# A recommendation tower: ten tables looked up on TensorE instead of eight, sixteen gathered, and the loop unrolled

## The edit

The kernel is written anew around the same stages, without loops. Two more tables (one of 1,250 rows, one of 1,000) move from the gathered set to the looked-up one, so GpSimd issues 16 indirect DMAs for each tile instead of 18, and reads the indices where they lie, in the tile that holds all of them. Each group of four gathered rows has its own wait for its buffer. The look-ups take one pair of samples (256 columns) at a time, one pair ahead, from a ring of 12 chunks of the 0/1 matrix. The 128 products of a tile are issued in quarters of 32 with look-ups, turns and layers between them. Packing goes tile by tile, in 18 DMAs each. The copies into embT move to ScalarE. The rows of W1 are put in the order of z on the host.

```diff
-LOOKED_UP = (8, 12, 17, 19, 20, 22, 24, 26)
+LOOKED_UP = (2, 8, 12, 17, 19, 20, 22, 24, 26, 1)
...
+SLOT_FEATURE = [0] + GATHERED + list(LOOKED_UP)
+QUARTERS = 4
+RING = 12
+BLOCK = P // BLOCKS
...
-        ids_now = [sb(f"ids_now{p}", [P, NUM_TABLES], I32) for p in range(2)]
-        onehot = [sb(f"onehot{b}", [P, HALF_CHUNKS, WIDE], F32R) for b in range(2)]
+        onehot = sb("onehot", [P, RING, PAIR], F32R)
-        gram = sb("gram", [P, F, PAIR])
+        gram = [sb(f"gram{p}", [BLOCKS * QUAD, F, BLOCK]) for p in range(2)]
...
+        JOBS = [(0, PAIR)] * LAST + [(0, P), (P, P)]
+        def pack(engine, t, packs, packed):
+            p = t % 2
+            for (f, g, row, n), b in packs:
+                at = P * p + BLOCK * b
+                engine.dma_start(z[row:row + n, :, at:at + BLOCK],
+                                 gram[p][QUAD * b + g:QUAD * b + g + n, f:f + CHUNKS, :]).then_inc(packed, 16)
+
+        def move_gram(copy, t, h, c):
+            x = PER_QUAD * (HALVES * c + h)
+            return copy(gram[t % 2][:, :, x:x + PER_QUAD],
+                        gram_ps[h][BLOCK * c:BLOCK * c + BLOCK, :, :].rearrange("f s g -> f g s"))
...
+            for t in range(LAST_TILE):
+                j, k = divmod(t, 2)
+                sp.wait_ge(gram_moved, HALVES * (t + 1))
+                if j > 0:
                     sp.wait_ge(h1_done, M1 * j)
...
+                pack(sp, t, PACKS, z_packed[k])
+                if k == 0 and 2 <= j + 1 <= LAST:
+                    load_bottom(j + 1)
+                if j + 2 <= LAST:
+                    load_wide(j + 2, k)
...
-            def gather(i, p, first):
-                if not first:
-                    pool.wait_ge(group_turned, NG * (2 * i + p - 1))
-                    pool.wait_ge(ids_staged, 2 * i + p - 1)
-                else:
-                    pool.wait_ge(first_ids_loaded[p], 16)
-                pool.sem_inc(tile_begun, 1)
-                for g, features in enumerate(GROUPS):
-                    for f in features:
-                        pool.indirect_dma_start(
-                            rows[p][:, GATHERED.index(f), :], None, tables[f - 1],
-                            bass.IndirectOffsetOnAxis(ap=ids_now[p][:, f - 1:f], axis=0),
-                        ).then_inc(gathered[p][g], 16)
-
-            for p in range(2):
-                gather(0, p, True)
-            with pool.Fori(1, NPAIR_TILES) as i:
-                for p in range(2):
-                    gather(i, p, False)
+            def gather(t, g):
+                if t > 1:
+                    pool.wait_ge(group_turned, NG * (t - 2) + g + 1)
+                for f in GATHERED[GROUP * g:GROUP * (g + 1)]:
+                    pool.indirect_dma_start(
+                        rows[t % 2][:, GATHERED.index(f), :], None, tables[f - 1],
+                        bass.IndirectOffsetOnAxis(ap=ids_all[:, t, f - 1:f], axis=0),
+                    ).then_inc(gathered[t % 2][g], 16)
...
+            for t in range(TILES):
+                for g in range(NG):
+                    gather(t, g)
...
+            def look_up(j, n, half):
+                c0, hc = chunks_before(j, n, half), half_chunks[n]
+                if j == 0 and half == 0:
                     pe.wait_ge(low_cast, n + 1)
+                if half == 0 and NL * j + n >= 2:
+                    pe.wait_ge(looked_staged, NL * j + n - 1)
+                pe.wait_ge(onehot_built, c0 + hc)
+                for c in range(hc):
+                    k = hc * half + c
+                    for part in (high[n], low[n]):
+                        mm = pe.matmul(looked_ps[n % 2][:, 0:PAIR], part[0:PARTS_ROWS, k, :],
+                                       onehot[0:PARTS_ROWS, (c0 + c) % RING, :],
+                                       start=(k == 0 and part is high[n]),
+                                       stop=(k == chunks_of[n] - 1 and part is low[n]))
+                mm.then_inc(looked_up, hc)
...
+            def grams(t, quarter):
+                h, part = divmod(quarter, QUARTERS // HALVES)
+                if quarter == 0:
+                    pe.wait_ge(group_placed, NG * (t + 1))
+                    pe.wait_ge(bottom_placed, t + 1)
+                    pe.wait_ge(lookup_placed, 2 * (t + 1))
+                if part == 0 and t > 0:
+                    pe.wait_ge(gram_moved, HALVES * (t - 1) + h + 1)
+                span = PER_QUAD * HALVES // QUARTERS
+                for q in range(span * part, span * (part + 1)):
                     for c in range(NQUAD):
+                        s = P * (t % 2) + BLOCK * (c % 2) + QUAD * (c // 2) + PER_QUAD * h + q
+                        e = embT[:, s, :]
                         mm = pe.matmul(gram_ps[h][QUAD * c:QUAD * c + F, q, :], e, e, start=True, stop=True)
+                if part == QUARTERS // HALVES - 1:
+                    mm.then_inc(gram_done, 1)
...
+            def even_slot(t):
+                j = t // 2
+                u = j - 1
+                ahead = j + 1 <= LAST
+                grams(t, 0)
+                if ahead:
+                    look_up(j + 1, 0, 0)
+                    look_up(j + 1, 0, 1)
+                grams(t, 1)
+                if ahead:
+                    look_up(j + 1, 1, 0)
+                turn(t + 1, 0)
+                if ahead:
+                    look_up(j + 1, 1, 1)
+                grams(t, 2)
+                if u >= 0:
+                    layer1(u, 0)
+                if ahead:
+                    look_up(j + 1, 2, 0)
+                turn(t + 1, 1)
+                if ahead:
+                    look_up(j + 1, 2, 1)
+                grams(t, 3)
+                if u >= 0:
+                    layer1(u, 1)
+                if ahead:
+                    look_up(j + 1, 3, 0)
+                turn(t + 1, 2)
+                if ahead:
+                    look_up(j + 1, 3, 1)
+                if u >= 0:
+                    layer1(u, 2)
+                turn(t + 1, 3)
+                if ahead:
+                    look_up(j + 1, 4, 0)
+                if u >= 0:
+                    layer1(u, 3)
+                if ahead:
+                    look_up(j + 1, 4, 1)
+
+            def odd_slot(t):
+                j = t // 2
+                u = j - 1
+                grams(t, 0)
+                look_up(j + 1, SET, 0)
+                look_up(j + 1, SET, 1)
+                grams(t, 1)
+                look_up(j + 1, SET + 1, 0)
+                look_up(j + 1, SET + 1, 1)
+                turn(t + 1, 0)
+                grams(t, 2)
+                look_up(j + 1, SET + 2, 0)
+                if u >= 0:
+                    layer2(u, 0)
+                look_up(j + 1, SET + 2, 1)
+                turn(t + 1, 1)
+                grams(t, 3)
...
+                look_up(j + 1, SET + 4, 0)
+                look_up(j + 1, SET + 4, 1)
+                turn(t + 1, 3)
+                if u >= 0:
+                    layer3(u)
+
+            for j in range(LAST):
+                even_slot(2 * j)
+                odd_slot(2 * j + 1)
+            even_slot(LAST_TILE - 1)
...
+            def build_onehot(j, n, half):
+                c0, hc = chunks_before(j, n, half), half_chunks[n]
+                k = n // SET
+                dve.wait_ge(wide_loaded[k], 16 * (j + 1))
+                if c0 + hc > RING:
+                    dve.wait_ge(looked_up, c0 + hc - RING)
+                for c in range(hc):
+                    r = hc * half + c
+                    ins = dve.tensor_scalar(onehot[:, (c0 + c) % RING, :], ids_wide[k][:, n % SET, :],
+                                            row_number[chunks_of[n]][:, r:r + 1], None, ALU.is_equal)
+                ins.then_inc(onehot_built, hc)
...
+    W_top1 = np.asarray(inputs["W_top1"])
...
+                w1_rows[row + i, k] = W_top1[row_of[tuple(pair)]]
```

More of the change, by code:

```diff
@@ L40 @@
 F = NUM_TABLES + 1
-LOOKED_UP = (8, 12, 17, 19, 20, 22, 24, 26)
+LOOKED_UP = (2, 8, 12, 17, 19, 20, 22, 24, 26, 1)
 GATHERED = [f for f in range(1, F) if f not in LOOKED_UP]
+NL = len(LOOKED_UP)
+NGATHERED = len(GATHERED)
 GROUP = 4
-PARTS = 2
-def evenly_spaced(features, most):
-    runs = []
-    for f in features:
-        run = runs[-1] if runs else []
-        if run and len(run) < most and (len(run) == 1 or f - run[-1] == run[-1] - run[-2]):
-            run.append(f)
-        else:
[L55 to L61, removed]
-SET = NL // 2
[L63 to L72, removed]
+NG = NGATHERED // GROUP
+assert NG == 4 and NG * GROUP == NGATHERED
+SLOT_FEATURE = [0] + GATHERED + list(LOOKED_UP)
+FIRST_GATHERED = 1
+FIRST_LOOKED = 1 + NGATHERED
+SET = NL // 2
+assert SET * 2 == NL
+PARTS_ROWS = 125
+PAIR = 2 * P
 QUAD = 32
@@ L99, in tower @@
     TILES = B // P
[L100 to L103, removed]
+    NP = B // PAIR
+    H1, H2 = b1.shape[1] * P, b2.shape[1] * P
     M1, M2 = H1 // P, H2 // P
     chunk_rows = [ZROWS] * CHUNKS + [P]
[L106 to L114, removed]
```

(253 more changed lines are left out.)

420 lines of the change are left out of this document (160 added, 260 removed).

## The program it belongs to

```python
e = jnp.stack([tbl_0[ids[:, 0]], ..., tbl_25[ids[:, 25]]], axis=1)
all_emb = jnp.concatenate([bottom_output[:, None, :], e], axis=1)      # [2048, 27, 128]
gram = jnp.einsum('bfd,bgd->bfg', all_emb, all_emb)
z = gram[:, _TRIU_I, _TRIU_J]                                          # [2048, 351]
h = jnp.concatenate([z, bottom], axis=1)
h = jnp.maximum(h @ W_top1 + b_top1, 0.0)                              # 479 -> 512
h = jnp.maximum(h @ W_top2 + b_top2, 0.0)                              # 512 -> 256
y = h @ W_top3                                                         # 256 -> 1
```

## Baseline

| What | Value |
|---|---|
| timed runs, us | 432.89, 433.64, 621.01; median 433.64 |
| the profiled execution, span in us | 701.2 |
| PE busy, us (share) | 383.4 (55%) |
| POOL busy | 286.0 (41%) |
| DVE busy | 168.3 (24%) |
| ACT busy | 153.0 (22%) |
| the chain that ended last | PE 52%, issue 41%, DMA 4%, ACT 2% |
| mean granted TensorE clock | 0.732 of full speed |

### Profiler output for the unedited kernel

The page is one execution under the profiler, slowest core; times in us unless marked ns, Lnnn a source line. Parts: engine busy times, 40 slices in busy tenths (PEclk is TensorE's granted clock), DMA queues, the critical chain, the costliest instruction groups (busy, mean ns, idle before and its releaser), DMA issues.

```text
span 701.2 us, 12532 instructions
## 1 busy us (share of the span) xinstructions
PE 383.4 (55%) x5364; PEld 294.9 (42%) x5364; DVE 168.3 (24%) x375; ACT 153.0 (22%) x264; POOL 286.0 (41%) x299
## 2 busy tenths in 40 slices
PE   1550931691845829268193663728638194562587
PEld 0440720571724617146171542616426173441476
DVE  3440910160311502125030330304304050010220
ACT  1240210440302403032030421205012041210343
POOL 6545677027063360723607144170442706335001
PEclk9885875695775958569586785857859587595599
DMA  5456232032011310103102041020310211111100
GB/s 144 131 124 173 70 98 53 11 95 53 12 42 28 102 49 8 51 21 100 49 9 53 22 107 39 18 54 23 99 38 21 52 25 44 28 31 45 26 12 13
DMA packets 29295, 38.06 MB, mean 54 GB/s; under 512 B 8954, under 2 KB 19169, under 8 KB 29244
## 3 DMA queue, kind: packets, MB, share of 16 engines
q0 software_dynamic: 9312, 18.94, 10.6%
q1 hardware_dynamic: 16944, 16.78, 8.9%
q10 hardware_dynamic: 2988, 1.56, 0.8%
HBM read 34.16 MB, written 0.01 MB: 49 GB/s over the span
## 4 chain that ended last, share of the span: by engine, by line
PE 52%; issue 41%; DMA 4%; ACT 2%; SPq 0%; DVE 0%; ACTq 0%; DVEq 0%
PE looked_ps L358 18%; PE gram_ps L384 15%; PE mlp_ps L416 9%; PE turned L370 5%; PE mlp_ps L428 4%; DMA gram<-tbl 3%; ACT embT L560 1%; PE mlp_ps L436 1%; ACT gram L215 1%; SPq L233 0%; DMA z<-gram 0%; ACT staged L553 0%; DVE onehot L479 0%; ACT parts L566 0%; ACT embT L225 0%
## 5 line engine op out<-in xcount | busy, mean ns | idle before, releaser
L335 POOL DMA_INDIRECT rows<-tbl,ids_now x288 | 282.1, 980 | 359.4 <-DVE ids_now L470 252.0
L384 PE MATMUL gram_ps<-embT 128*27 128x27 f32 x4096 | 108.7, 206 | 260.4 <-issue 252.1
L384 PEld LDWEIGHTS gram_ps<-embT 128*27 128x27 f32 x4096 | 75.8, 117 | 299.3 <-issue 298.6
L358 PE MATMUL looked_ps<-onehot,parts 125*128 125x512 f32 x512 | 143.3, 431 | 50.9 <-issue 27.2
L479 DVE TENSOR_SCALAR onehot<-ids_wide,row_number 128x512 fp32r<-128x512 int32 x256 | 106.9, 483 | 149.7 <-PE looked_ps L358 122.2
L215 ACT COPY gram<-gram_ps 27x432 f32<-27x432 f32 x124 | 63.4, 511 | 357.8 <-PE gram_ps L384 331.1
L358 PEld LDWEIGHTS looked_ps<-onehot,parts 125*128 125x128 f32 x512 | 101.3, 207 | 75.7 <-issue 54.1
L225 DVE COPY embT<-turned 128x512 f32<-128x512 f32 (+2 forms) x84 | 49.6, 592 | 339.7 <-PE turned L370 339.5
L416 PE MATMUL mlp_ps<-z,w 126*128 126x256 f32 (+1 forms) x216 | 56.0, 401 | 1.9 <-DMA z<-gram 1.9
L370 PE MATMUL turned<-identity,rows 128*128 128x128 f32 x288 | 53.0, 301 | 2.5 <-issue 2.0
L416 PEld LDWEIGHTS mlp_ps<-z,w 126*128 126x128 f32 x216 | 41.7, 218 | 7.4 <-DMA z<-gram 2.2
(11 more groups left out here) (18 smaller groups left out, 41.0 us busy)
## 6 DMA issues: line engine op xcount, KB each, us to landing
ids_wide<-ids_looked SPq DMA_DIRECT2D x32, 256.0 KB
rows<-tbl,ids_now POOLq DMA_INDIRECT x288
gram<-tbl SPq DMA_DIRECT2D x6, 500.0 KB
bottom<-bottomT SPq DMA_DIRECT2D x8, 128.0 KB
gram<-tbl ACTq DMA_DIRECT2D x2, 500.0 KB
z<-gram SPq DMA_DIRECT2D x7, 78.0 KB
w<-W ACTq DMA_DIRECT2D x1, 512.0 KB
z<-gram SPq DMA_DIRECT2D x7, 69.0 KB
```

The source lines that it names most:

```text
L335: pool.indirect_dma_start(rows[p][:, GATHERED.index(f), :], None, tables[f - 1], bass.IndirectOffsetOnAxis(ap=ids_now[p][:, f - 1:f], axis=0),
L358: mm = pe.matmul(looked_ps[n % 2][:], parts[0:VROWS, n, part, HALF_CHUNKS * half + c, :], onehot[half][0:VROWS, c, :], start=(half == 0 an ...
L384: mm = pe.matmul(gram_ps[h][QUAD * c:QUAD * c + F, q, :], e, e, start=True, stop=True)
```

## On the chip

The edit cost 15.7% of the run time.

The kernel after the change took 501.12 us (median of four runs, 499.55 to 502.61), the kernel before 433.26 us: a ratio of 1.157 with a 95% interval of 1.149 to 1.164. It is 16% slower, where 400 us were forecast. The profiled execution had a span of 497.7 us.

The account below looks back on a forecast made before the run. TensorE was to replace GpSimd's gathers as the bound: start-up 60 us, seven pairs about 320 us, the first 10 us less, and 30 us for the last pair, packs and layers, sum 400 us; range 366 to 432 us.

Parts of the forecast that it names:

- 45 us, some 47 with waits: TensorE's work for a pair: turns 8.4 us, products 4.8 us, layers 11.3 us, look-ups 20.5 us, then waits.
- 310 were forecast: Seven pairs with look-ups: about 320 us, 10 us less because the first has no layers.
- That gathers bound the kernel before: GpSimd before the change: a gather starts every 1.25 us, 22.5 us a tile of 18, 360 us for 16 tiles.
- the prediction's sum for this kernel, 429 us: Kernel before: 12 us to first indices, 360 us of gathers, 42 us to the last pack, about 15 us behind.
- The price of the look-ups: On TensorE, 164 matmuls of 256 columns a pair, estimated at 0.125 us each, 20.5 us.
- the named way to lose: Shorter look-up matmuls fail to hide weight loads: 0.17 us each, 7 us more a pair, 450 us; slower by over 2% 0.10.
- The turns: On TensorE, 32 turns a pair at 0.26 us each, 8.4 us.
- The products: On TensorE, four halves of products a pair, 4.8 us.
- the forecast reason: With 16 gathers GpSimd needs 40 us a pair, so TensorE becomes the bound at 45 us, some 47 with waits.
- Start and end: Start-up, with ten tables loaded, split and looked up, 60 us; last pair, packs and layers add 30 us.
- The starved products: Long runs of products on TensorE starve for instructions: 41% of the 701 us execution's chain is issue, 414 us remain without it.

## Afterwards

### Why the prediction was wrong

**The main cause.** The change made the kernel 68 us slower mostly because of one load in the wrong place. The bottom vectors of the next pair are issued on SyncE behind 18 packs that take 14.3 us to issue; ScalarE stands 14 us for them in each of six pairs (86.4 us in all), ahead of the copy that frees a look-up bank; the banks stay full, and TensorE waits (55.8 us in all). In the kernel before, the same load was issued ahead of its nine packs. With the load alone moved ahead of the packs the kernel took 442.4 us, 59 us less; with the load issued a pair earlier through a third buffer, and the order kept, it took 442.4 us as well.

**The step that failed.** The prediction put a pair at "45 us, some 47 with waits", TensorE's work and 2 us, and had no term for SyncE's queue. The change turns 9 pack DMAs for a pair into 36. The median pack costs 0.78 us of issue in the trace after the change, and two runs of 18 took 14.3 and 14.7 us, so a pair is 29 us of SyncE, with loads that other engines wait for behind it. The price stood in the trace of the kernel before: 72 packs of 6 to 78 KB cost SyncE 0.75 us each (median), which makes 27 us for 36. Measured, seven pairs took 371 us where 310 were forecast, 53 us a pair and not 47. The Trainium skill, page "Perfetto Trace Analysis", section "What 'DMA-bound' means", says that a DMA slice on the issuing engine is descriptor generation and not data movement, and that this sequencer can be the bound; the trace agrees that it can hold up the rest: 14.3 us of issue for 18 DMAs, which land 1.7 us after their issue (median, at most 1.9 us). What SyncE does in that time no run shows. The Trainium skill, page "DMA: Bandwidth & Descriptors", section "Issuing engines are not separate DMA queues", calls the sequencer's time usually small relative to the DMA; here it was 0.78 us against 1.7 us, and 18 issues came one after the other.

**That gathers bound the kernel before was right.** With 16 gathers a tile in place of 18 and all else as it was, the kernel before took 404.5 us, 30 us less. In a second trace of the kernel before (432.2 us) GpSimd goes from gather to gather for 46.4 to 47.5 us a pair, with the same 0.30 us between two tiles as between two gathers. That the prediction's sum for this kernel, 429 us, came so close was luck in part: it had the last gather done at 372 us and 57 us behind it; this trace has 403 and 28 us.

**The price of the look-ups was right.** A matmul of 256 columns took 0.119 us, where 0.125 us was estimated and 0.17 us was the named way to lose. That way did not come about; the time ended on the other side by another. Two other terms of TensorE's 45 us were wrong and nearly cancel. The turns were put at 0.26 us each, 8.4 us a pair, from a row (four in 1.05 us) at a granted clock of 0.50; at 1.00 four take 0.44 us, so 32 take 3.5 us. The products were put at 4.8 us; issued in quarters they kept TensorE busy for 7.4 to 8.5 us a pair in the kernel with the load moved. There TensorE was busy for 43 to 44 us of a pair.

**What remains after the load is moved.** The change is then still slightly slower, 442.4 against 434.9 us (a ratio of 1.016, 1.000 to 1.033), and so is the kernel with the third bottom buffer (1.019, 1.011 to 1.027). The seven pairs take the forecast 310 us, but not for the forecast reason alone. One z makes a loop: the packs wait for the first layer of the pair before, and the next first layer waits for 36 packs. With a fifth of the look-up matmuls left out, one turn of the loop still took 44.7 us with TensorE busy for 39.7 us of it at the full granted clock, and the ratio to the kernel before fell only from 1.016 to 1.002. With nine tables in place of ten nothing was gained (445.4 us); with two z tiles beside that the time fell to 427.5 us. So a pair went from 46.4 us or more, bound by gathers, to about 45.9 us, bound by the packs' loop and TensorE nearly at once; that the pairs came out at the forecast 310 us is partly luck. How much of the 45.9 us TensorE alone would need with ten tables was not separated.

**Start and end were too small.** The first product came at 72.4 us (60 forecast), and the stretch behind the last look-up took 54 us (30 forecast). The end has 18 pack issues in a row and then ScalarE's own packs ahead of a copy that the layers need; moving nine of the 18 to GpSimd by itself gave nothing (444.0 us), and the chain then has ScalarE's packs in that place. What both together would give with ten tables was not tried. With the load moved these two terms were 75 and 56 us, 41 us over the forecast, which is all that still parted that kernel's 442 us from 400 us.

**The starved products.** The prediction took long runs of small products for the reason of the 701 us execution. With the products back in halves, on the kernel with the load moved, the time was 445.1 us, 1.025 (1.017 to 1.032) against 1.016 (1.000 to 1.033): no gain of quarters is shown. None of these executions was one of the long ones, so they say nothing of those. What made the profiled execution of the kernel before so much longer stays open.

### What to carry to other kernels

Count the DMAs that a change issues on each queue and price them by the issue rows, as work that the issuing engine does one after the other; then look at what stands behind them and who waits for it. Where work moves off one engine, compare the next bounds with the gain: here gathers at 46.4 us a pair or more gave way to a loop of 45 to 46 us. A single buffer that the consumer must leave before the producer may start adds their times; the second z was worth 18 us with nine tables, more than the choice of nine or ten tables (3 us).

### What was not expected of the hardware

A pack of z from SBUF to SBUF, of 1.5 to 19.5 KB, held SyncE for 0.78 us (median of 279), and in the kernel before a pack of 6 to 78 KB held it for 0.75 us, while loads of 500 KB or more issued in 0.4 us where the queue was free. With nine tables TensorE had less to do, and the seven pairs took longer, 319 us against 310; part of what an idle stretch costs is paid after it. In the kernel with nine tables the view of windows has the gap of 3.5 us, the layer behind it, and a later stretch (start and end, length, busy us of PE, PEld, DVE, ACT and POOL with counts, granted clock, DMA share, GB/s):

```profile
249.00:253.00 4.00, 0.47 (x8) 0.39 (x8) 0.54 (x3) 0.00 (x0) 3.08 (x4) 0.80 0.36 110
252.70:257.00 4.30, 4.25 (x12) 3.56 (x13) 0.00 (x0) 0.46 (x1) 1.83 (x2) 0.50 0.42 138
260.00:263.00 3.00, 3.00 (x54) 2.75 (x46) 0.94 (x4) 1.60 (x4) 2.09 (x4) 1.00 0.19 49
```

Behind the gap the granted clock is 0.50, the lower of the two levels (1.2 GHz), and eight matmuls of the layer take 3.75 us; at 1.00 (2.4 GHz) eight take 1.93 us.
